# The residual, norm, tanh and logits between two graph layers move into the first layer's chunk loop

**Trace summary.** The page is one execution under the profiler, slowest core; times in us unless marked ns, Lnnn a source line. Parts: engine busy times, 40 slices in busy tenths (PEclk is TensorE's granted clock), DMA queues, the critical chain, the costliest instruction groups (busy, mean ns, idle before and its releaser), DMA issues. The chain is left out here.

```text
span 1715.2 us, 29743 instructions
## 1 busy us (share of the span) xinstructions
PE 1498.4 (87%) x10533; PEld 1188.6 (69%) x10533; DVE 1097.9 (64%) x2954; ACT 405.5 (24%) x1033; POOL 465.9 (27%) x494
## 2 busy tenths in 40 slices
PE   3699999999999945899989998996199799999997
PEld 2466666666666635799979997996056477777775
DVE  8588988988888865687668766886745631111111
ACT  4144444443434314200020002000423201111000
POOL 5477777777777711000000000000000000000000
PEclk9699999999999965899989998998599899999998
DMA  7644444444444404344044304431266300000100
GB/s 258 162 115 125 125 117 124 121 125 115 118 118 116 108 14 117 87 94 92 10 87 96 68 1 90 94 66 39 64 174 177 101 1 0 0 1 0 46 16 17
DMA packets 185531, 145.91 MB, mean 85 GB/s; under 512 B 85989, under 2 KB 176726, under 8 KB 184998
## 3 DMA queue, kind: packets, MB, share of 16 engines
q1 hardware_dynamic: 171066, 115.84, 25.3%
q0 software_dynamic: 13344, 27.57, 6.8%
q10 hardware_dynamic: 972, 0.62, 0.1%
HBM read 92.35 MB, written 27.84 MB: 70 GB/s over the span
## 5 line engine op out<-in xcount | busy, mean ns | idle before, releaser
L398 POOL DMA_INDIRECT e_q<-q_table,src_i x417 | 420.7, 1009 | 164.2 <-issue 150.4
L1676 DVE SCALAR_TENSOR_TENSOR g_acc<-g_acc,g_al,counts 128x640 f32<-128x640 f32 x375 | 326.4, 887 | 96.5 <-PE g_ps L1748 85.8
L1748 PE MATMUL g_ps<-g_val,g_acc 128*128 128x129 f32 x2500 | 285.9, 277 | 4.0 <-ACT g_val L1626 1.9
L1748 PEld LDWEIGHTS g_ps<-g_val,g_acc 128*128 128x128 f32 x2500 | 284.0, 194 | 4.7 <-ACT g_val L1626 4.3
L2426 PE MATMUL i_pZ<-counts,i_first 128*128 (+1 forms) x1500 | 204.8, 298 | 11.5 <-DVE i_first L2484 11.0
L843 PE MATMUL e_pC<-e_koh,e_loh 128*128 128x448 bf16 x834 | 178.1, 338 | 22.5 <-DVE e_koh L638 19.6
L2426 PEld LDWEIGHTS i_pZ<-counts,i_first 128*128 128x128 bf16 x1500 | 147.5, 98 | 66.7 <-issue 13.2
L638 DVE TENSOR_SCALAR e_koh<-e_iota,e_key 128x800 bf16<-128x800 f16 x417 | 170.2, 435 | 0.2 <-PE e_pC L843 0.2
L661 DVE CUSTOM_DVE_ANT_0 e_z<-e_z,e_a,e_lin 128x128 f32<-128x128 f32 x417 | 125.6, 349 | 68.2 <-ACT e_z L499 68.1
L843 PEld LDWEIGHTS e_pC<-e_koh,e_loh 128*128 128x128 bf16 x834 | 75.9, 99 | 120.7 <-DVE e_koh L638 43.6
L488 ACT ACTIVATE e_found<-e_pC 128x448 bf16<-128x448 f32 (+1 forms) x278 | 124.7, 502 | 101.8 <-PE e_pC L843 101.8
(11 more groups left out here) (335 smaller groups left out, 1495.7 us busy)
## 6 DMA issues: line engine op xcount, KB each, us to landing
e_eT<-in_edge_T SPq DMA_DIRECT2D x139, 192.0 KB
turned<-g_room SPq DMA_DIRECT2D x100, 160.0 KB, 2.1
v_slot<-turned SPq DMA_DIRECT2D x100, 160.0 KB, 2.4
counts<-counts SPq DMA_DIRECT2D x3, 2400.0 KB, 16.0
e_drow<-in_dst_jp SPq DMA_DIRECT2D x139, 48.0 KB
e_q<-q_table,src_i POOLq DMA_INDIRECT x417
e_kwin<-k_table SPq DMA_DIRECT2D x139, 16.1 KB
k_table<-counts SPq DMA_DIRECT2D x5, 322.5 KB, 6.9
```

The source lines that it names most:

```text
L398: nc.gpsimd.indirect_dma_start(out=q_rows[:, g % RING, k, :], out_offset=None, in_=table, in_offset=bass.IndirectOffsetOnAxis(ap=ids[:, g, ...
L1676: nc.vector.scalar_tensor_tensor(ring[:, n % SLOT, :], r[:, c % 2, :], C[:, b:b + 1], counts[:, b, c * CHUNK:(c + 1) * CHUNK], ALU.max, AL ...
L1748: ins = nc.tensor.matmul(pO[c % 2][:, at(k, WD):at(k, WD) + WD], ring[:, n % SLOT, k * P:(k + 1) * P], val[:, b, :], start=(b == 0 and k i ...
```

**Timings so far.**

- median of 3 runs: 1719.31 us (1717.13 to 1720.55)
- profiled execution, its own time: 1716.98 us
- profiled execution, span: 1715.2 us
- TensorE matmul busy: 1498.4 us (87%)
- VectorE busy: 1097.9 us (64%)
- ScalarE busy: 405.5 us (24%)
- GpSimd busy: 465.9 us (27%)
- attention products (L1748, all three layers): 285.9 us and 143.7 us
- attention weights (L1676, all three layers): 326.4 us

**Computes.**

```python
x = x + L0(relu(layernorm(x)), edge_attr_128, edge_index, ...)
h = relu(layernorm(x))
for l in range(3):                                   # L1
    h = gat_layer(h, src, dst, n, W[l], a_src[l], a_dst[l], b[l])   # softmax over a node's edges
    h = relu(h)
x = x + h
x2 = tanh(relu(layernorm(x)))                        # L2
neighs = x2[cols]
score = neighs @ high_atts - 0.5 * (neighs @ diff_atts)
e = exp(score - segment_max(score, rows)[rows])
out = segment_sum(neighs * (e / segment_sum(e, rows)[rows])[:, None], rows)
x = x + tanh(out)
x = x + L3(relu(layernorm(x)), ...)
return x
```

**Patch.** In the last attention layer (not on the general path) VectorE adds the chunk to x instead of applying the ReLU alone; ScalarE sums the rows, takes the squares about the mean, stores the new x, takes the root and the tanh; VectorE centres, inverts the root and takes the logits. `x` is loaded a chunk at a time into the unused `hT` on ScalarE's queue. The four parts on VectorE stand at blocks 4, 8, 10 and 13 of the next chunk, and behind the loop for the last chunk. The stage `residual("r1", ...)` goes, and so do the tanh, logits and weight row at the start of `local_layer`. The logits pass between the stages in `scores`.

```diff
+        al_next = scores[:, 3 * D + 2:3 * D + 2 + NB]
...
+            fused = last and not general
+            x = hT[:, :].rearrange("p (b d) -> p b d", b=GB)
+            total, square_sum, nmean, rstd = m, amax, R[:, 1, 0:NB], al[:, 1, :]
+            w_att, w_diff = scores[:, 0:D], rows[:, NB - 1, :]
...
                 def _(sp):
+                    if fused:
+                        sp.dma_start(w_att, T["L2_gnn_high_atts"].broadcast_to([P, D])).then_inc(S["w_att"], 16)
+                        sp.dma_start(w_diff, T["L2_gnn_diff_atts"].broadcast_to([P, D])).then_inc(S["w_att"], 16)
...
                 def _(act):
+                    def load_x(c):
+                        nc.scalar.dma_start(x, node_view(x_dram)[:, group(c), :]).then_inc(S["x_in"], 16)
+
+                    def residual_and_norm(c):
+                        act.wait_ge(S["x_new"], c + 1)
+                        for k, b in enumerate(blocks(c)):
+                            ins = nc.scalar.activation(x[:, k, :], x[:, k, :], ACT.Copy, accum_out=total[:, b:b + 1])
+                        ins.then_inc(S["summed"], 1)
+                        act.wait_ge(S["summed"], c + 1)
+                        nc.scalar.activation(nmean[:, group(c)], total[:, group(c)], ACT.Copy, scale=-1.0 / D).then_inc(S["mean"], 1)
+                        act.wait_ge(S["mean"], c + 1)
+                        for k, b in enumerate(blocks(c)):
+                            ins = nc.scalar.activation(pL[:, k * P:(k + 1) * P], x[:, k, :], ACT.Square, bias=nmean[:, b:b + 1], accum_out=square_sum[:, b:b + 1])
+                        ins.then_inc(S["squared"], 1)
+                        nc.scalar.dma_start(node_view(x_dram2)[:, group(c), :], x).then_inc(S["x_out"], 16)
+                        act.wait_ge(S["var"], c + 1)
+                        nc.scalar.activation(rstd[:, group(c)], square_sum[:, group(c)], ACT.Sqrt).then_inc(S["std"], 1)
+                        act.wait_ge(S["centred"], c + 1)
+                        act.wait_ge(S["rstd"], c + 1)
+                        for b in blocks(c):
+                            ins = nc.scalar.activation(rows[:, b, :], rows[:, b, :], ACT.Tanh, scale=rstd[:, b:b + 1])
+                        ins.then_inc(S["tanh"], 1)
+                        act.wait_ge(S["x_out"], 16 * (c + 1))
+                        if c + 1 < NG:
+                            load_x(c + 1)
+
+                    if fused:
+                        load_x(0)
...
                             if not last:
                                 turn_act(act, S, c)
                                 linear_act(act, S, c, c, wide)
+                            else:
+                                residual_and_norm(c)
                             if c + 2 < NG:
                                 copy_rho(c + 2)
...
-                        def relu(c):
+                        def add(c):
                             dve.wait_ge(S["h"], c + 1)
-                            v = rows[:, c * GB:(c + 1) * GB, :]
-                            nc.vector.tensor_scalar(v, v, 0.0, None, ALU.max)
+                            dve.wait_ge(S["x_in"], 16 * (c + 1))
+                            nc.vector.scalar_tensor_tensor(x, rows[:, group(c), :], 0.0, x, ALU.max, ALU.add).then_inc(S["x_new"], 1)
+
+                        def centre(c):
+                            dve.wait_ge(S["mean"], c + 1)
+                            for k, b in enumerate(blocks(c)):
+                                ins = nc.vector.tensor_scalar(rows[:, b, :], x[:, k, :], nmean[:, b:b + 1], 0.0, ALU.add, ALU.max)
+                            ins.then_inc(S["centred"], 1)
+                            dve.wait_ge(S["squared"], c + 1)
+                            nc.vector.tensor_scalar(square_sum[:, group(c)], square_sum[:, group(c)], 1.0 / D, EPS, ALU.mult, ALU.add).then_inc(S["var"], 1)
+
+                        def invert(c):
+                            dve.wait_ge(S["std"], c + 1)
+                            nc.vector.reciprocal(rstd[:, group(c)], rstd[:, group(c)]).then_inc(S["rstd"], 1)
+
+                        def logits(c):
+                            dve.wait_ge(S["tanh"], c + 1)
+                            if c + 1 < NG:
+                                dve.wait_ge(S["spread"], c + 2)
+                            for k, b in enumerate(blocks(c)):
+                                ins = nc.vector.tensor_tensor_reduce(out=h_new[:, k, :], in0=rows[:, b, :], in1=w_att, scale=1.0, scalar=0.0, op0=ALU.mult, op1=ALU.add,
+                                                                     accum_out=al_next[:, b:b + 1])
+                            step(ins)
+
+                        if fused:
+                            dve.wait_ge(S["w_att"], 32)
+                            step(nc.vector.scalar_tensor_tensor(w_att, w_diff, -0.5, w_att, ALU.mult, ALU.add))
...
-                                if b == 5 and c and last:
-                                    relu(c - 1)
+                                if c and last:
+                                    for at_b, part in ((4, add), (8, centre), (10, invert), (13, logits)):
+                                        if b == at_b:
+                                            part(c - 1)
...
                         normalise(NG - 1)
                         if last:
-                            relu(NG - 1)
+                            for part in (add, centre, invert, logits):
+                                part(NG - 1)
...
         def local_layer(hN, source, target):
...
+                al, total = al_next, nmean
...
-                        for g in range(NG):
-                            v = hN[:, group(g), :]
-                            nc.scalar.activation(v, v, ACT.Tanh).then_inc(S["tanh"], 1)
...
-                        dve.wait_ge(S["w_in"], 32)
-                        step(nc.vector.scalar_tensor_tensor(w_row[:, 0, :], w_row[:, 1, :], -0.5, w_row[:, 0, :], ALU.mult, ALU.add))
-                        for g in range(NG):
-                            dve.wait_ge(S["tanh"], g + 1)
-                            for b in range(g * GB, (g + 1) * GB):
-                                ins = nc.vector.tensor_tensor_reduce(out=junk[:, b, :], in0=hN[:, b, :], in1=w_row[:, 0, :], scale=1.0, scalar=0.0, op0=ALU.mult, op1=ALU.add,
-                                                                     accum_out=al[:, b:b + 1])
-                            step(ins)
                         logit_range(step, dve, al, rng, neg, S, pC, ranges[:, 3:4], False)
...
         gat_layers(hbuf, False, src_i, dst_i, tiles, alpha_sum, flag)
         end_stage()
-        residual("r1", hN, x_dram, x_dram2, loops=None)
-        end_stage()
         local_layer(hN, x_dram2, x_dram3)
```

More of the change, by code:

```diff
@@ L1557, in gat @@
                                                  "rng_t", "rng_s", "rng_b", "args", "exps", "scaled", "diag", "spread", "r", "p", "p_used",
-                                                 "z_own", "h", "ones", "no_loops")}
+                                                 "z_own", "h", "ones", "no_loops",
+                                                 "w_att", "x_in", "x_out", "x_new", "summed", "mean", "squared", "centred", "var", "std", "rstd", "tanh")}
             ROWS = ((0, 9), (9, 17), (17, NB))[layer]
@@ L1573, in gat @@
             C, B, rho = al2, ap, R[:, 0, :]
+            fused = last and not general
+            x = hT[:, :].rearrange("p (b d) -> p b d", b=GB)
+            total, square_sum, nmean, rstd = m, amax, R[:, 1, 0:NB], al[:, 1, :]
+            w_att, w_diff = scores[:, 0:D], rows[:, NB - 1, :]
+            group = lambda c: slice(c * GB, (c + 1) * GB)
+            blocks = lambda c: range(c * GB, (c + 1) * GB)
             if general:
@@ L1943, in local_layer @@
                 rest = slot[:, 1, :, :].rearrange("p c n -> p (c n)").bitcast(fp32)[:, 0:2 * GB * WD].rearrange("p (t b w) -> p t b w", t=2, b=GB)
-                junk = space[:, 0:NP].rearrange("p (b d) -> p b d", b=NB)
-                late = xr[:, 1, :, :].rearrange("p b d -> p (b d)")
-                w_row, ones = late[:, 0:2 * D].rearrange("p (t d) -> p t d", t=2), late[:, 2 * D:2 * D + P]
+                ones = xr[:, 1, 0, :]
                 fin = scores[:, 0:2 * (WD + 2)].rearrange("p (t w) -> p t w", t=2)
-                small = scores[:, 2 * (WD + 2):2 * (WD + 2) + 6 * NB + 8]
-                al, A, total, nmean, square_sum, rstd = (small[:, t * NB:(t + 1) * NB] for t in range(6))
-                rng = small[:, 6 * NB:6 * NB + 8]
+                small = scores[:, 2 * (WD + 2):2 * (WD + 2) + 4 * NB + 8]
+                A, nmean, square_sum, rstd = (small[:, t * NB:(t + 1) * NB] for t in range(4))
+                al, total = al_next, nmean
+                rng = small[:, 4 * NB:4 * NB + 8]
                 neg = A
@@ L1954, in local_layer @@
                 pO = pb(s, "v_pO", [P, 1024])
```

(4 more changed lines are left out.)

**Effect.** New time over old: 0.9859, so faster.

The changed kernel takes 1693.94 us at the median of 4 runs (1691.64 to 1698.97), the kernel before 1719.76 us (1717.13 to 1720.55). The ratio is 0.9859, with a 95% interval of 0.9844 to 0.9874: 25.8 us less by the medians.

The account below looks back on a forecast made before the run. The prediction took TensorE to set the pace in chunks 1 to 4, with nothing overlapping in the 39.2 us stretch after the layer's ReLU. Its sum: 1719.3 - 26 + 5.5 + 1.4 = 1700 us, range 1693 to 1708 us.

Parts of the forecast that it names:

- The saved stretch: Between the last attention layer's ReLU and the local range reduction: 39.2 us of serial work replaced, 26 us saved.
- the last chunk's tail: After the last five node blocks: add, copies, squares, table loads, tanh, dot products and hand-overs, 12 us plus 1.2 us stage end.
- copies and squares: In the tail on ScalarE: five of each at 0.3 to 0.4 us plus accumulator reads, 5 to 6 us.
- The delay per chunk: Chunks 1 to 4 of the last attention layer: 1.4 us of TensorE delay each, 5.5 us in all.
- VectorE's wait for ScalarE's squares: Inside chunks 1 to 4 of the last attention layer: the wait costs nearly 1 us more.
- accumulator read: In the tail's ScalarE copies and squares: 0.19 us added for each read.
- work piled on VectorE while its lead is thin: In the chunks: 3.1 us of added VectorE work falls in blocks 4 to 13, after the 1.8 us normalisation.
- The late attention rows: At the last attention layer's start: the rows load late and delay the first diagonal by 1.4 us.

**Why the prediction was right.**

**The main cause.** The kernel is 25.8 us faster because work for twenty of the 25 node blocks left a serial stretch and runs beside TensorE. From the last chunk's normalisation to the range reduction of the local logits it took 41.57 us before and takes 14.05 us after, 27.5 us less. Shown by undoing the hiding alone: with the same four parts run chunk by chunk behind the last products, and the old stage still gone, the kernel took 1735.13 us in its one run, 18.9 us more than the kernel before (1716.24 us beside it). Each chunk's chain is then 11.06 us long. Four such chains, 44 us, lie in TensorE's shadow in the changed kernel, and they cost it 1.28 us. Removing the stage and its barrier without the hiding gained nothing: a chunked chain in the open takes longer than the whole-array stage it replaced. What an earlier load of x alone would have saved, with the whole-array passes kept, no run shows; VectorE waited 8.60 us for that load before.

**The total.** The forecast was 1700 us, within 1693 to 1708 us. The measured 1693.94 us lies 0.9 us above the lower end: direction and mechanism were right, and the gain was larger than the 19 us that were forecast.

**The saved stretch: right, by a little too small.** The prediction put a 39.2 us stretch against 13.2 us for the last chunk's tail and the stage end, 26 us saved. The trace has 27.5 us. The tail from the add at 1198.42 us to the reduction at 1210.56 us is 12.1 us. Its copies and squares took 3.9 us (1199.28 to 1203.14 us) where 5 to 6 us were counted.

**The delay per chunk: mis-sized.** The prediction counted 1.4 us of TensorE delay for each of four chunks, 5.5 us. The chunks' normalisations moved from 29.00 us apart to 29.49, 29.48 and 29.31 us, and not at all in the last: 1.28 us. With the work of the first four chunks left out they were 29.00, 28.99 and 29.00 us apart. The term that was mis-sized is VectorE's wait for ScalarE's squares, priced at nearly 1 us; in the loop it was nothing. The squares were done at 1088.42 us and VectorE reached the variance at 1088.59 us, so it didn't wait. The prediction's sum for the tail adds 0.19 us for each accumulator read to each pass of 0.3 to 0.4 us; that the price of the wait came about in the same way is likely, but the prediction doesn't say so. In the trace the next pass starts before that read has ended: copies followed each other every 0.29 us, squares every 0.38 us. The mechanism behind the rest, work piled on VectorE while its lead is thin, was right: VectorE waited 0.63 us for tanh, took the logits and then made the next diagonal (per-node factors that TensorE spreads over the partitions), and TensorE waited after that. With tanh and logits taken out of the loop the chunks were 29.00 us apart again, and the last chunk, which has no next diagonal to make, lost nothing.

**The late attention rows: right.** The rows that weight the logits are loaded at the layer's start, and VectorE waits for them before it makes the first diagonal; forecast was a delay of 1.4 us. TensorE's wait for the first diagonal grew from 2.51 to 3.81 us, 1.3 us, and with the rows combined in block 20 of the first chunk it was 2.51 us again. In the two other kernels that wait for the rows there it was 3.54 and 3.64 us.

**The sum.** From the layer's start to the range reduction the traces give -27.5 us for the stretch, +1.28 us in the chunks and +2.56 us in the first chunk, -23.7 us, against the prediction's -19.1 us; the timed ratio's interval is 0.9844 to 0.9874, or 21.7 to 26.8 us. Of the 2.56 us, 1.3 us are the rows and the rest is the layer's first 30 products on TensorE, 6.34 us long where the kernel before had 5.07 us. The prediction has no term for that rest; it made up for part of the gain that was forecast too small, and that is luck. TensorE's granted clock was 0.50 there until 1054 us, its level of 1.2 GHz, and 1.00 thereafter, 2.4 GHz, some 5.7 us after the first product; in the kernel before it rose about 3 us after. TensorE had been idle for parts of the time before in both. Whether the change causes this stays open: the first attention layer's first 30 products, whose code no kernel here alters, took between 5.32 and 6.12 us in the traces of six kernels (before, changed, and four variants of the changed one). The Trainium skill, "TensorE: Matmul & The Clock Gate", Part 1, states that the number of products at the low clock varies from run to run of one kernel; the traces, one of each kernel, agree as far as they go, with that spread of time.

**Two halves of the change.** With residual and norm alone in the loop, and tanh and logits back in the local stage, the kernel was at 0.9886 of the time before, where the whole change is at 0.9859. By the traces that half alone brings 196.52 - 175.73 = 20.8 us of the 23.7 us between the layer's start and the range reduction. Tanh and logits shorten the serial stretch by 6.84 us more and give back 1.28 us in the chunks and up to 2.67 us in the first chunk, of which 1.3 us are the rows.

**What to carry to other kernels.**

A stage between two TensorE-bound loops costs its whole serial length; cut into the chunks of the loop before, all but the last chunk's chain can hide where the other engines have slack there. Here 44 us of chains cost 1.28 us. Read that price from the distances between one event per chunk, not from busy shares, and look for it where parts follow each other closely, here logits and the next diagonal. With nothing beside it the chunked chain was worse than the stage it replaced, 58.29 against 41.57 us behind the last normalisation.

**What the runs showed that was not expected.**

An accumulating pass on ScalarE costs less than its rows add up to: a 296 ns copy and a 186 ns read of the accumulator repeat every 0.29 us, since pass and read overlap. The last chunk's chain of add, norm, tanh and logits is 10.6 us (1198.42 to 1209.01 us) where the sum of the rows had suggested 12.

The two function table loads of every chunk, five for the root and five for tanh at 1283 ns each, take 12.8 us of ScalarE in all. The last chunk's lie in the open: there the root's load began 0.03 us after the last read ended and the root itself 0.01 us after the load. The Trainium skill, "ScalarE: Activation LUTs", section "What ACT_TABLE_LOAD costs", gives the same 1283 ns for the load and about 1380 ns for a drain with it; the load agrees, and no drain shows in these rows. In the other chunks the root's load ran while VectorE made weights, and VectorE took the inverse without a marked wait. The tanh's load (1090.52 to 1091.80 us in the chunk shown) comes before the tanh for which VectorE then waits 0.63 us; that the wait would go without this load is an estimate from these rows, and no run takes the load out alone.
